# Clustering block on one core: rows gathered channel-major, similarities spread over channels by matmuls, norms moved behind the mixing

### Which function is being tuned?

```python
y = jnp.einsum('nchw,dc->ndhw', x, Wp) + bp[None, :, None, None]
# regions: m = 8 images x 8 heads x 2 x 2; l = 64 x 64 pixels; s = 64 centres; scv = 32
nx = x_point / jnp.maximum(jnp.linalg.norm(x_point, axis=2, keepdims=True), 1e-12)
nc = c_point / jnp.maximum(jnp.linalg.norm(c_point, axis=2, keepdims=True), 1e-12)
sim = jax.nn.sigmoid(alpha * jnp.einsum('mlc,msc->mls', nx, nc) + beta)
mv, idx = sim.max(axis=2), sim.argmax(axis=2)             # idx made global per region
agg = cat_c.at[idx].add(mv[:, None] * cat_x)              # values and a column of ones
agg = agg[:, :-1] / agg[:, -1:]
disp = mv[:, None] * agg[idx]                             # gather, weighted by similarity
out = jnp.einsum('nchw,dc->ndhw', disp, Wm) + bm[None, :, None, None]
```

### Which lines change?

The gather's operands are swapped: the table is now the stationary one and the turned one-hot rows move, 256 columns at a time, so the result has channels on partitions and needs no transpose. Two matmuls (`j`) write to partitions 0 to 63 and 64 to 127 of the same columns. The similarity has to stand on channels too: its three bf16 parts are packed by ScalarE for two groups together (`mvp`), turned by a DMA (`mvt`), spread over the channels by matmuls with a 0/1 selector (`sel`) into PSUM, and copied to SBUF by ScalarE (`mvx`). VectorE multiplies the two, and ScalarE makes the high part from that product in SBUF. The gather lags are one step shorter. TensorE's order becomes: product, point projection, value projection, mixing, norms, gather, aggregation, spread. VectorE's order becomes: statistics, maximum, argument, one-hot rows, reciprocal, pooled chunk, values, low part `yl`, residual, guard of the norms, weighting. GpSimd's low part of the weighted rows moves to the front of its step, and ScalarE's order changes likewise.

```diff
 # TensorE
-                if on(J1):
-                    pe.wait_ge(s_te[J1 % 4], upto(J1 // 4, 16 * TILES))
...
-                    for t in range(TILES):
-                        for kt in range(KT):
-                            c = t * 256 + kt * 64
-                            for part in range(3):
-                                op = mm(g_bank[:, c:c + 64], hot_t[:, J1 % HOTS, kt, t * P:(t + 1) * P],
-                                        tab[:, J1 // GROUPS % 2, part, kt].rearrange("p j c -> p (j c)"),
-                                        start=part == 0, stop=part == 2)
-                    op.then_inc(s_g, 1)
                 if on(G2):
                     b = G2 % 2
                     pe.wait_ge(s_vs, upto(G2 - 1))
+                    pe.wait_ge(s_mx, upto(JX - 1))
...
+                if on(G1):
+                    pe.wait_ge(s_sq, upto(G1))
+                    pe.wait_ge(s_yl, upto(G1))
+                    for t in range(TILES):
+                        for m in range(M):
+                            c = HEADS * t + HPM * m
+                            op = mm(n_ps[:, c:c + HPM], ysq[:, m, t * P:(t + 1) * P], hsum[:, :, 0], start=True,
+                                    stop=True)
+                    op.then_inc(s_n2, 1)
                 if on(J1):
-                    pe.wait_ge(s_d, upto(J1))
+                    pe.wait_ge(s_te[J1 % 4], upto(J1 // 4, 16 * TILES))
+                    pe.wait_ge(s_d, upto(before(J1)))
...
                     for m in range(M):
-                        for t in range(TILES):
-                            c = t * 256 + m * P
-                            op = nc.tensor.transpose(g_bank[:, m * PX + t * P:m * PX + (t + 1) * P],
-                                                     weighted[:, c:c + P], ident[:, :])
-                    op.then_inc(s_dt, 1)
+                        for part in range(PARTS):
+                            for j in range(2):
+                                kt = 2 * m + j
+                                op = mm(g_bank[64 * j:64 * j + 64, m * PX:(m + 1) * PX],
+                                        tab[:, J1 // GROUPS % 2, part, kt].rearrange("p j c -> p (j c)"),
+                                        hot_t[:, J1 % HOTS, kt], start=part == 0, stop=part == PARTS - 1)
+                    op.then_inc(s_g, 1)
...
-                if on(G1):
-                    pe.wait_ge(s_sq, upto(G1))
-                    pe.wait_ge(s_yl, upto(G1))
... (the norms, moved up)
+                if on(JX):
+                    q, e = JX // 2, JX % 2
+                    pe.wait_ge(s_mt[q % 2], upto(q // 2, 16))
+                    pe.wait_ge(s_vs, upto(min(G2, NG - 1)))
+                    pe.wait_ge(s_mx, upto(before(JX)))
...
+                    for m in range(M):
+                        for t in range(TILES):
+                            for j in range(2):
+                                h = HPM * m + 2 * j
+                                c = m * PX + t * P
+                                op = mm(x_bank[64 * j:64 * j + 64, c:c + P],
+                                        sel[:, e, t, h:h + 2].rearrange("p h c -> p (h c)"),
+                                        mvt[:, q % PAIRS, :], start=True, stop=True)
+                    op.then_inc(s_ex, 1)
 # VectorE
-                    V.tensor_tensor(g_out.rearrange("p (a c) -> p a c", c=CH) if J1 >= late and J1 % 2 else
-                                    gath[:, :].rearrange("p (a c) -> p a c", c=CH),
-                                    g_bank[:, :].rearrange("p (a c) -> p a c", c=CH),
-                                    mv[:, J1 % SIGS].rearrange("p t (h o) -> p (t h) o", o=1).broadcast_to(
-                                        [P, TILES * HEADS, CH]), ALU.mult).then_inc(s_d, 1)
...
+                for n, c in units_at(i):
+                    pool_chunk(n, c)
                 if on(G2):
                     ... (values: v_ps times mv)
+                if on(G1):
+                    dve.wait_ge(s_sq, upto(G1))
                     for m in range(M):
...
+                    op.then_inc(s_yl, 1)
+                if on(J2):
+                    dve.wait_ge(s_o, upto(J2))
+                    V.tensor_tensor(xr[:, J2 % SLOTS], xr[:, J2 % SLOTS], o_ps, ALU.add).then_inc(s_res, 1)
                 if on(G1):
                     dve.wait_ge(s_n2, upto(G1))
                     V.tensor_scalar(rnorm[:, :], n_ps[:, 0:TILES * HEADS], NORM2_MIN, None, ALU.max).then_inc(s_nc, 1)
+                if on(J1):
+                    dve.wait_ge(s_g, upto(J1))
+                    dve.wait_ge(s_mx, upto(J1))
+                    dve.wait_ge(s_dl, upto(before(J1)))
...
+                    V.tensor_tensor(d_all[:, :, :].rearrange("p m f -> p (m f)"), g_bank[:, :], spread,
+                                    ALU.mult).then_inc(s_d, 1)
 # ScalarE
+                if on(JD):
+                    act.wait_ge(s_d, upto(JD))
...
+                    nc.scalar.activation(d_high[:, :, :], d_all[:, :, :], ACT.Copy).then_inc(s_dh, 1)
+                if on(JX):
+                    act.wait_ge(s_ex, upto(JX))
...
+                    nc.scalar.activation(spread, x_bank[:, :], ACT.Copy).then_inc(s_mx, 1)
...
-                    nc.scalar.activation(d_high[:, :, :], d_bank[:, :].rearrange("p (m f) -> p m f", m=M), ACT.Copy)
-                    nc.scalar.activation(d_all[:, :, :], d_bank[:, :].rearrange("p (m f) -> p m f", m=M), ACT.Copy
-                                         ).then_inc(s_dh, 1)
+                if on(G3):
...
+                    nc.scalar.activation(
+                        mvp[:, q % 2, 64 * e:64 * e + PARTS * TILES * HEADS].rearrange(
+                            "p (q a) -> p q a", q=PARTS),
+                        vtop[:, parts(G3), :, :, CH].rearrange("p q t h -> p q (t h)"), ACT.Copy).then_inc(s_mp, 1)
 # SyncE
+                if on(i - 4) and i % 2:
+                    transpose_mv((i - 4) // 2)
```

More of the change, by code:

```diff
@@ L21 @@
 LN2 = 0.6931471805599453
-GATHER = 21
-MIX = 22
-ADD = 23
+GATHER = 20
+MIX = 21
+ADD = 22
 AHEAD = 4
@@ L31 @@
 FIRST = 12
-SIGS = 20
+SIGS = 2
+PAIRS = 8
 def upto(index, each=1):
@@ L126, in cluster_block @@
         other_line = sb("other_line", [P, 16])
-        vals = sb("vals", [P, 5, TILES, HEADS, CH + 1])
+        vals = sb("vals", [P, 4, TILES, HEADS, CH + 1])
         vtop = vals[:, :, :, :, :].rearrange("p q t h c -> p q t (h c)").bitcast(BF16).rearrange(
             "p q t (h c e) -> p q t h c e", h=HEADS, e=2)[:, :, :, :, :, 1]
-        REST2 = 2
+        REST1, REST2 = 1, 2
         rank = sb("rank", [P, TILES, HEADS])
@@ L136, in cluster_block @@
         zero = sb("zero", [P, 1, P], BF16)
-        gath = sb("gath", [P, TILES * HEADS * CH])
+        mvp = sb("mvp", [P, 2, P], BF16)
+        mvt = sb("mvt", [P, PAIRS, P], BF16)
+        sel = sb("sel", [P, 2, TILES, HEADS, CH], BF16)
+        middle_line = sb("middle_line", [P, 16])
+        mvx = sb("mvx", [P, M * PX])
         dsq = sb("dsq", [P, M, PX])
@@ L174, in cluster_block @@
         ones = sb("ones", [P, 1])
-        ident = sb("ident", [P, P])
         gsum = sb("gsum", [P, P])
@@ L240, in cluster_block @@
         s_agg = sem("aggregated")
+        s_mp = sem("similarity_parts")
+        s_mt = sems("similarity_turned", 2)
+        s_ex = sem("similarity_spread")
+        s_mx = sem("similarity_copied")
         s_tread = sem("aggregate_read")
@@ L244, in cluster_block @@
         s_d = sem("weighted")
-        s_dt = sem("weighted_transposed")
         s_dh = sem("weighted_high")
@@ L330, in lagged, with parts @@
             return i - lag if i - lag < late else i - lag - 1 if i - lag - 1 >= late else -1
-        second = [vals[:, 0].rearrange("p t h c -> p (t h c)")[:, 0:TILES * HEADS * CH], ysq, xh[:, 0], xl[:, 0], bank[1]]
-        sets = [(gath, dsq, dh, dl, bank[6]), second]
+        second = [vals[:, 0].rearrange("p t h c -> p (t h c)")[:, 0:M * PX], ysq, xh[:, 0], xl[:, 0], bank[1], bank[2]]
+        sets = [(mvx[:, :], dsq, dh, dl, bank[6], bank[3]), second]
         def whole(G):
-            return 0 if G % 2 == 0 else 4
-        def rest1(G):
-            return 1 if G % 2 == 0 else 3
+            return 0 if G % 2 == 0 else 3
+        def parts(G):
+            return slice(0, 3) if G % 2 == 0 else slice(1, 4)
         def weighted_set(J):
@@ L406, in transpose_hot, with transpose_mv @@
                                            ).then_inc(s_te[G % 4], 16)
+            def transpose_mv(q):
+                sp.wait_ge(s_mp, upto(2 * q + 1))
+                sp.wait_ge(s_ex, upto(2 * (q - PAIRS) + 1))
+                sp.wait_ge(s_mt[q % 2], upto(q // 2 - 1, 16))
+                sp.dma_start_transpose(mvt[:, q % PAIRS, :], mvp[:, q % 2]).then_inc(s_mt[q % 2], 16)
             def band_groups(n, b):
@@ L498, in _ @@
         def _(pool):
-            pool.memset(ident[:, :], 0.0)
+            pool.memset(sel[:, :, :, :, :], 0.0)
+            pool.memset(mvp[:, :, :], 0.0)
```

(150 more changed lines are left out.)

### What does the profiler show before the change?

The page is one execution under the profiler, slowest core; times in us unless marked ns, Lnnn a source line. Parts: engine busy times, 40 slices in busy tenths (PEclk is TensorE's granted clock), DMA queues, the critical chain, the costliest instruction groups (busy, mean ns, idle before and its releaser), DMA issues.

```text
span 4731.9 us, 140607 instructions
## 1 busy us (share of the span) xinstructions
PE 4446.1 (94%) x51792; PEld 4274.1 (90%) x51792; DVE 3600.0 (76%) x7894; ACT 2761.4 (58%) x7819; POOL 3080.0 (65%) x3517
## 2 busy tenths in 40 slices
PE   2888999999999999999999999999999999999992
PEld 2788999999999999999999999999999999999982
DVE  5766688887888878887788878888788877777763
ACT  5555566665666656665666656666566655555542
POOL 2454565666766677767667667667676766776662
PEclk8999999999999999999999999999999999999996
DMA  5544455576877767877777767788677775666668
GB/s 181 125 102 110 110 123 127 131 190 163 191 188 189 190 170 190 189 188 179 178 189 188 187 166 188 190 189 192 160 190 191 189 172 145 156 151 156 154 154 262
DMA packets 1824970, 802.44 MB, mean 170 GB/s; under 512 B 1629328, under 2 KB 1629728, under 8 KB 1824288
## 3 DMA queue, kind: packets, MB, share of 16 engines
q1 hardware_dynamic: 1824288, 793.44, 68.5%
HBM read 398.82 MB, written 260.05 MB: 139 GB/s over the span
## 4 chain that ended last, share of the span: by engine, by line
PE 80%; POOL 6%; issue 5%; POOLq 2%; DMA 2%; ACT 2%; DVE 2%; SPq 1%; ACTq 0%; DVEq 0%
PE bank L1150 54%; PE bank L1317 9%; PE bank L1258 7%; PE bank L1303 4%; PE bank L1289 4%; POOL xl L741 2%; POOL fin L701 1%; POOL vals L694 1%; POOL vals L750 1%; DMA chunk<-x 1%; DVE hot L1060 1%; DMA out<-fin 1%; DMA xr<-x 1%; POOL dl L758 0%; POOLq L596 0%
## 5 line engine op out<-in xcount | busy, mean ns | idle before, releaser
L741 POOL TENSOR_TENSOR xl<-xr,xh 128x512 fp32r<-128x512 f32 x512 | 654.7, 1279 | 1124.9 <-ACT xh L892 1110.4
L867 ACT ACTIVATE yh<-bank,bpf 128x256 fp32r<-128x256 f32 x1024 | 430.1, 471 | 1068.4 <-PE bank L1150 1068.4
L1050 DVE TENSOR_TENSOR gath<-bank,mv 128x512 f32<-128x512 f32 x503 | 347.8, 691 | 620.7 <-PE bank L1258 620.6
L1035 DVE TENSOR_REDUCE rank<-bank 128x8 f32<-128x512 f32 x1024 | 697.5, 689 | 99.4 <-PE bank L1150 77.2
L758 POOL TENSOR_TENSOR dl<-dsq,dh 128x512 fp32r<-128x512 f32 x503 | 656.0, 1304 | 78.6 <-ACT dsq L931 78.4
L1150 PE MATMUL bank<-xh,wph 128*128 128x256 f32 x2048 | 582.3, 284 | 78.3 <-POOL xl L741 46.0
L1060 DVE TENSOR_TENSOR hot<-bank,rank 128x512 bf16<-128x512 f32 x1024 | 654.4, 680 | 0.0
L1150 PE MATMUL bank<-ch,yh 128*128 128x256 f32 x2048 | 625.0, 305 | 0.0
L1150 PE MATMUL bank<-wph,xh 128*128 128x256 f32 x2048 | 612.3, 299 | 0.0
L908 ACT ACTIVATE dh<-bank 128x512 fp32r<-128x512 f32 x503 | 300.4, 597 | 476.2 <-PE bank L1289 475.8
L1150 PE MATMUL bank<-dh,wmh 128*128 128x256 f32 x2012 | 568.2, 282 | 10.2 <-POOL dl L758 10.2
(11 more groups left out here) (200 smaller groups left out, 12661.0 us busy)
## 6 DMA issues: line engine op xcount, KB each, us to landing
xr<-x SPq DMA_DIRECT2D x1024, 128.0 KB, 2.5
mixed<-xr SPq DMA_DIRECT2D x480, 256.0 KB, 2.6
chunk<-x SPq DMA_DIRECT2D x448, 256.0 KB, 4.0
fin<-mixed SPq DMA_DIRECT2D x448, 256.0 KB, 3.7
out<-fin SPq DMA_DIRECT2D x896, 128.0 KB, 3.4
xr<-x SPq DMA_DIRECT2D x64, 256.0 KB, 6.6
hot_t<-hot SPq DMA_TRANSPOSE x1024, 2.5
out<-hot_t SPq DMA_DIRECT2D x18, 512.0 KB, 6.0
```

Source lines behind the costliest of these rows:

```text
L741: pool.tensor_tensor(xl[:, G0 % 2], xr[:, G0 % SLOTS], xh[:, G0 % 2].bitcast(F32), ALU.subtract).then_inc(s_xl, 1)
L867: op = nc.scalar.activation(yh[:, m], y_ps[:, m], ACT.Identity, bias=b[:, m:m + 1])
L1035: op = V.tensor_reduce(rank[:, t], sims[t], axis=AX.X, op=ALU.max)
L1050: V.tensor_tensor(g_out.rearrange("p (a c) -> p a c", c=CH) if J1 >= late and J1 % 2 else gath[:, :].rearrange("p (a c) -> p a c", c=CH), ...
```

### How long did it take before?

| | |
|---|---|
| time, median of 3 runs | 4737.06 us (4732.34 to 4737.7) |
| the profiled execution: time, span | 4733.63 us, 4731.9 us |
| mean granted TensorE clock | 0.98 of full |
| PE busy | 4446.1 us, 94% |
| DVE busy | 3600.0 us, 76% |
| ACT busy | 2761.4 us, 58% |
| POOL busy | 3080.0 us, 65% |
| chain that ended last | PE 80% |
| L1258 gather matmuls, 128x64 bf16, x12288 | 453.0 us busy |
| L1035 DVE maximum of the product, x1024 | 689 ns each |
| L1060 DVE one-hot rows, x1024 | 680 ns each |

### What happened to the run time?

The kernel now needs 5.3% more time.

The changed kernel takes 4985.09 us (4980.19 to 4988.66) against 4736.35 us of the kernel before: a ratio of 1.053 (95% interval 1.051 to 1.054), some 249 us more. The profiled execution spans 4983.8 us, with a mean granted clock of 0.957 of full speed in place of 0.98.

The account below looks back on a forecast made before the run. TensorE was taken to bound the kernel at 8.41 us a step; 0.30 us saved less 0.2 us wait nets 0.1 us on 500 steps: 4737 - 50 - 8 (less lag) + 20 (special steps) = about 4700 us, range 4585 to 4815.

Parts of the forecast that it names:

- The gather's price: TensorE's new gather and spread: paired matmuls share passes, six gather passes taking 0.69 us and four spreading passes 0.25 us.
- the saving on TensorE: TensorE's ordinary step: old gather and transposes (1.24 us) go, new gather and spread come, saving 0.30 us a step.
- the size of the wait for yl: TensorE before the norms, now behind the mixing: a wait of 0.2 us a step for VectorE's low parts.
- the sum: VectorE's chain from second product (1.7 us) through values product (4.45 us) to low parts, ending near 5.9 us.
- The prediction's own case for a slower kernel: VectorE's chain becomes the loop: 0.45 us wait a step takes all saving back, near 4800 us; slower given 0.36.
- all steps with special work: Steps with region statistics or two pooled chunks, where VectorE falls behind: they give back some 20 us.

### Why the prediction missed

**Main cause.** The kernel was slowed by where the norms were put, not by the new gather. The squared-norm matmuls, moved from the end of TensorE's step to right behind the mixing, wait there for `yl`, the low part of the points that VectorE makes, and all later matmuls of TensorE stand behind them in order. TensorE stood 364.6 us in that wait, against 28.3 us in the kernel before. With the norms alone put back at the end (their guard behind VectorE's product) the changed kernel took 4614.49 us in place of 4985.09, 2.5% less than the kernel before. With the norms left where they are and only `yl` made ahead of the values on VectorE, it took 4753.86 us.

**The gather's price was right.** The prediction said that two matmuls which write to opposite halves of the partitions share a pass, so that twelve gather matmuls of 256 columns take 0.69 us and the eight spreading ones 0.25 us. The trace shows 0.68 and 0.32 us. The mechanism shows too: the two matmuls of a pair start 3 to 4 ns apart, and the pairs of the gather 0.11 us apart, which is as far apart as single 256-column matmuls start in the projections of the same step. The pairs of the spread start 0.055 us apart, as close as estimated; what the spread takes beyond the estimate lies behind its last pair, which has 0.15 us to the next product. The Trainium skill, "TensorE: Matmul & The Clock Gate", Part 3 (Packing small matmuls), says that matmuls with few output channels, placed in different column groups of the array, run concurrently; the trace agrees. The aggregation came cheaper beside it, 0.41 us in place of 0.51. With the norms last, an ordinary step took 8.05 us in place of 8.41, so that the saving on TensorE, put at 0.30 us a step, was 0.36.

**The step that failed first: the size of the wait for yl.** The prediction saw the wait and put it at 0.2 us a step. It was 0.53 us: the value product was read 4.58 us into the step and not 4.45, `yl` ended at 6.06 us and not near 5.9, and the norms started 0.14 us after that, a delay that the sum does not have. The sum also leaves out the pooled chunk ahead of the values (0.63 us), which costs nothing there: in steps without one the values are read about as late (4.55 us), and only two chunks push them to 4.99 (medians over the middle of the run). An ordinary step took 8.5 to 8.6 us where the prediction had 8.3. The prediction's own case for a slower kernel, a wait of 0.45 us, gives such a step, in part by luck, as the wait was longer and the saving larger; its 4800 us is too low for that case by its own terms, which give 4737 + 0.15 x 500 - 8 + 20 = 4824 us. Small errors in a sum along VectorE do not average out in a closed loop; each is added to every step.

**The step that failed as badly: the turns of a region.** The prediction gave about 20 us to all steps with special work, without a working. Once in 16 steps a region ends and the table of its means is made, and the two steps at each such turn alone cost 155 us over the whole run. The other steps cost 96 us where the sum had them some 50 us shorter, so each of the two misses is near 140 us. The prediction had read the moves on TensorE and VectorE, but not what ScalarE's new order does: the copy of the region's totals stands behind the high part and the squares of the points, so GpSimd's denominators came late and VectorE stood 2.98 us before their reciprocal at one such turn (94.9 us over 32 turns, against 29.8 before the change), with `yl` behind it. When the copy was put back ahead and the reciprocal behind `yl`, the time fell to 4846.5 us and the two steps of a turn took as long as in the kernel before. With the norms last instead, the same wait of VectorE (97.5 us in all) was still there, but the turns were 3.3 us shorter each, 2.3 us more than any two steps gained: it had been the norms' early place that passed this part on to TensorE.

**What of the loss is accounted for.** Norms last, totals early and reciprocal behind `yl` together gave 4587.47 us, 398 us less than the changed kernel. The first edit alone gave 371 us, the other two alone 139 us; they overlap, as the order of the norms decides how much of a late `yl` reaches TensorE. Part of the loss is the clock, which falls behind the long waits at the turns: over the whole run TensorE was granted 1.2 GHz for 425 us in the changed kernel and for 194 us before (mean granted clock 0.957 and 0.980). Were all its work in the 231 us of difference twice as slow, that is at most some 115 us of the 249, an estimate from these figures. With the norms last it was 235 us, with all three edits 187 us, so this part goes with the waits. How the steps with other work beside (statistics, two pooled chunks, folding of weights) split between these causes was not separated.

### What carries over to other kernels?

A saving on the busiest engine is worth only what its waits leave over: when a matmul group is moved earlier on an engine that works in order, list what it waits for, and add up the producer's whole chain from the last thing that this engine gave it. If the sum closes within a step, it is a loop, and it needs spare time and not a tie. Look at the rare steps as well (here one in sixteen): a wait that is hidden behind slack in one order is passed on in full in another. Where an early place brings nothing that is needed, as for these norms, put the waiting group last.

### What was not expected of the hardware?

TensorE's granted clock after a short idle. At one turn of a region in the changed kernel TensorE stood 2.90 us until 4274.02 and then ran the eight norm matmuls of 4 columns, 1.02 us. During these the granted clock was still 1.00 of full speed; over the 5.48 us from 4274.02 on the mean was 0.69, as most of that stretch ran at the lower level of 1.2 GHz (columns: span, busy time of PE, PEld, DVE, ACT, POOL, granted clock, DMA share, GB/s; the first line is an ordinary step):

```profile
2852.60:2861.14 8.54, 8.17 (x94) 7.89 (x94) 7.05 (x15) 6.20 (x19) 6.15 (x6) 1.00 0.98 194
4274.02:4279.50 5.48, 5.48 (x56) 4.45 (x57) 2.23 (x6) 1.53 (x4) 3.96 (x6) 0.69 0.34 69
```

The twelve gather matmuls took 1.41 us there and 0.68 us in an ordinary step, so a turn pays for its wait a second time; this is part of why its second step is long (10.9 us), of which 4.4 us on average ran at the lower level. The Trainium skill, "TensorE: Matmul & The Clock Gate", in "Why this matters for your kernels", says that long idle gaps between bursts of matmuls bring the clock back to its lower level; the trace agrees that it falls behind an idle gap. It fell behind shorter gaps than those of that page, though at both places shown here with little work behind the gap: in the kernel before, TensorE for instance stood 1.07 us, ran eight matmuls of one column for about 0.9 us, and was soon at half clock:

```profile
2249.92 1.02 PE L1169 MATMUL bank<-small,ws 128*128 128x1 f32 x8 [1.07 <-ACT ws L805]
...
2252.00:2254.00 2.00, 2.00 (x10) 1.87 (x9) 0.01 (x1) 0.00 (x0) 0.65 (x1) 0.50 0.86 310
```

Which of the two, the gap or the thin matmuls behind it, the clock answers to was not separated. The stalls of 0.3 to 0.5 us in ordinary steps cost no clock: it was 1.00 there.
